# Reordering SyncE's queue in the key and value stage: key sends, transposed context pieces and the first attention fetches

### What does this kernel compute?

```python
text, ip_h = ctx[:, :end_pos], ctx[:, end_pos:]
q = split_heads(x @ w_q); k = split_heads(text @ w_k); v = split_heads(text @ w_v)
out_text = merge_heads(softmax(q @ k.T / sqrt(dh)) @ v)
# layer 0: out_ip = softmax(q @ k_ip.T / sqrt(dh) + mask) @ v_ip
# layer 1: qsem = l2norm(softmax(q @ k.T * scale) @ text); sem = qsem @ l2norm(ip_h)
#          out_ip = spatial_mask * softmax(q @ k_ip.T * scale + 0.5 * sem) @ v_ip
x = (out_text + out_ip) @ w_out + b_out + x
```

### What does the change do?

Only SyncE's program in `prepare` is edited. The sends of key rows m = 1 follow those of m = 0. The first two transposed pieces of the next batch are queued next, each behind its own wait; then the load of `e32` behind its wait for VectorE; then the other two pieces. The fetches of head pairs 0 and 1 and of the first values, which stood behind batches two and three and at the end, stand behind the value sends of the batch with index 1. The block still ends with a wait for all key sends.

```diff
                 for b in range(B):
                     send_keys(b, 0)
+                    send_keys(b, 1)
                     if b < B - 1:
+                        load_turned(b + 1, 0)
+                        load_turned(b + 1, 1)
                         sp.wait_ge(el_done, 2 * (b + 1))
                         sp.dma_start(e32[:], consts["ctx"][b + 1]).then_inc(ctx_loaded, 16)
-                    send_keys(b, 1)
-                    if b < B - 1:
-                        for kc in range(4):
-                            load_turned(b + 1, kc)
+                        load_turned(b + 1, 2)
+                        load_turned(b + 1, 3)
                     send_keys(b, 2)
                     if b < B - 1:
                         sp.wait_ge(freed[LASTF % 8], fills(b, LASTF))
                         send_v0(sp, K, VS, vaug, b)
                         send_cut_v(sp, K, VS, L, b)
-                    if b >= 2:
+                    if b == 1:
                         for m in range(3):
                             sp.wait_ge(k_sent[m], 16 * SENDS[m])
+                        sp.wait_ge(v_sent, 16 * b)
                         sp.wait_ge(L["filled_in"], 3)
                         sp.wait_ge(L["sent"][0], 16 * 8)
                         sp.wait_ge(L["sent"][1], 16 * 6)
-                        load_pair(sp, K, KS, QS, b - 2)
-                sp.wait_ge(v_sent, 16 * (B - 1))
-                load_v0(sp, K, VS, 0)
+                        for s in range(2):
+                            load_pair(sp, K, KS, QS, s)
+                        load_v0(sp, K, VS, 0)
                 sp.wait_ge(first["kb_in"], 32)
```

### What does the profiler show before the change?

How to read it: one execution, slowest core, us unless ns; L and a number is a source line. 1 busy time by engine, 2 the same in 40 slices (tenths; PEclk the granted TensorE clock), 3 DMA queues, 4 the chain that set the end, 5 groups by cost and what they waited for, 6 DMA issues and landing times. The chain is left out here.

```text
span 1514.7 us, 32039 instructions
## 1 busy us (share of the span) xinstructions
PE 1438.7 (95%) x12704; PEld 892.9 (59%) x12704; DVE 1109.8 (73%) x1571; ACT 1065.6 (70%) x1952; POOL 188.3 (12%) x397
## 2 busy tenths in 40 slices
PE   7788879999999998999999999999999999999998
PEld 5444423333333333677777777777777777777776
DVE  6776588887877878776677777777777777777742
ACT  1555558877877778776677777777777777787762
POOL 6333300001102012000011000000000000000000
PEclk9999969999999999899999999999999999999997
DMA  7476631211212212100001100110010001100000
GB/s 242 167 228 222 182 106 52 53 52 50 67 39 52 66 44 54 34 17 24 24 17 39 27 22 18 27 26 20 22 26 24 20 23 27 24 18 25 7 1 18
DMA packets 76484, 83.45 MB, mean 55 GB/s; under 512 B 18720, under 2 KB 63856, under 8 KB 75824
## 3 DMA queue, kind: packets, MB, share of 16 engines
q1 hardware_dynamic: 76336, 81.41, 19.0%
HBM read 55.26 MB, written 26.09 MB: 54 GB/s over the span
## 5 line engine op out<-in xcount | busy, mean ns | idle before, releaser
L1414 DVE TENSOR_TENSOR whole<-late,whole 128x1024 f16<-128x1024 f32 (+1 forms) x280 | 319.9, 1143 | 101.6 <-ACT whole L1254 98.4
L1140 PE MATMUL ps_v<-eh,whole 128*128 128x269 f16 x1040 | 292.9, 282 | 0.0
L1140 PE MATMUL ps_n<-eh,whole 128*128 128x269 f16 x1040 | 291.3, 280 | 0.0
L1399 DVE TENSOR_REDUCE mx<-ps_y 128x2 f32<-128x800 f32 (+2 forms) x227 | 223.7, 986 | 91.2 <-PE ps_y L1060 89.8
L1254 ACT CAST whole<-late 128x1024 f16<-128x1024 f32 (+1 forms) x280 | 275.6, 984 | 8.9
L1143 PE MATMUL ps_v<-eh,whole 128*128 128x269 f16 x960 | 269.2, 280 | 0.0
L1142 PE MATMUL ps_v<-el,whole 128*128 128x269 f16 x960 | 269.2, 280 | 0.0
L1143 PE MATMUL ps_n<-eh,whole 128*128 128x269 f16 x960 | 268.1, 279 | 0.0
L1142 PE MATMUL ps_n<-el,whole 128*128 128x269 f16 x960 | 267.9, 279 | 0.0
L1399 DVE TENSOR_REDUCE mx<-ps_x 128x2 f32<-128x800 f32 (+2 forms) x198 | 195.3, 986 | 74.7 <-PE ps_x L1060 73.2
L1399 DVE TENSOR_REDUCE mx<-ps_t 128x2 f32<-128x800 f32 (+2 forms) x215 | 211.3, 983 | 31.3 <-PE ps_t L1060 29.7
(11 more groups left out here) (428 smaller groups left out, 2050.3 us busy)
## 6 DMA issues: line engine op xcount, KB each, us to landing
e<-in_c_ctx SPq DMA_DIRECT2D x4, 1664.0 KB, 8.4
kb<-k_parts SPq DMA_DIRECT2D x80, 74.9 KB
kb<-k_parts SPq DMA_DIRECT2D x80, 74.7 KB
ctxT<-in_c_ctxT SPq DMA_DIRECT2D x12, 400.0 KB, 7.8
k_parts<-kp SPq DMA_DIRECT2D x12, 400.0 KB, 4.1
v_cols<-late SPq DMA_DIRECT2D x4, 1170.0 KB, 9.5
vb<-v_cols SPq DMA_DIRECT2D x40, 117.0 KB, 2.1
v_cols<-late SPq DMA_DIRECT2D x4, 1040.0 KB, 12.1
```

Source lines behind the costliest of these rows:

```text
L1140: pe.matmul(ps, hi, eh, start=(t == 0), stop=False)
L1399: nc.vector.tensor_reduce(mx[:, pair % 2, c, :], bank("max", pair, c)[:, :, 0:w], AX.X, ALU.max).then_inc(chunk_max, 1)
L1414: nc.vector.tensor_tensor(pl[s % 2][:, t0:t0 + w, :], ring[:, turn % EXPS, 0:w], ph[s % 2][:, t0:t0 + w, :], ALU.subtract).then_inc(low_do ...
```

### How long did it take before?

| what | value |
|---|---|
| median of three runs | 1518.61 us (1514.18 to 1518.83) |
| the profiled execution's own time | 1516.51 us |
| its span | 1514.7 us |
| PE, VectorE, ScalarE, GpSimd busy | 95%, 73%, 70%, 12% of the span |
| mean granted TensorE clock | 0.972 of full speed |
| `prepare` | about the first 188 us of the span |

### Faster or slower?

Slower: a run takes 0.53% more time than it did.

The changed kernel takes 1525.8 us (median of five runs, 1519.97 to 1526.11) where the kernel before takes 1518.61 us. The ratio is 1.0053 with a 95% interval of 1.0031 to 1.0074, so it is slower by 4.7 to 11.2 us; the medians differ by 7.2 us. The profiled execution took 1525.8 us with a span of 1524.0 us.

The account below looks back on a forecast made before the run. The first 188 us, where keys and values are made, set the attention's start at its barrier. Losses of 6, 4 and 1 us less 1 us gained made 10 us slower, 1528 us; predicted 1527 us, 1517 to 1535 us.

Parts of the forecast that it names:

- The shift of the issue: SyncE, three batch changes: context load moves back 5.5 + 2.2 less about 0.3, some 7.4 us, behind six sends and two pieces.
- The premise: SyncE's six key sends cannot start much earlier: they want GpSimd's eighth key remainder, 169.79 to 173.85 us in the last batch.
- The landing: VectorE's reductions over the context begin at 74.5 and 112.7 us, delays of 7.4 and 7.6 us, with 9.3 us to land.
- What a wait costs: VectorE's chain to the next batch's scale has slack; the three batch changes lose 6, 4 and 1 us.
- The fetches at the barrier: At the barrier before the attention, the last fetches leave SyncE's queue, priced at 1 us gained.
- The early pieces: Transposed pieces, which PE waited for before, now come early enough, giving slack at the batch changes.
- The rival: Context lands before VectorE needs it, early pieces remove about 6, 4 and 1 us of waits: about 1508 us; faster 0.12.

### Why was the prediction right?

The forecast was 1527 us, slower, and the kernel takes 1525.8 us. The main cause is that SyncE issues the next batch's context load 7.3 to 7.6 us later in each of three batches, behind six key sends and two transposed pieces, while VectorE's reduction over that context starts the chain to the next batch's scale.

- **The shift of the issue.** Forecast: 7.4 us, six sends and two pieces less about 0.3 us. Measured: 7.6 us in the first batch (57.80 to 65.39 us), and 7.3 us in each of the next two once the loss so far is taken off. The total came out because two of its terms missed in opposite ways, which is luck: the six sends were priced at 5.5 us and the two pieces at 2.2 us, but in the second batch change the sends took at most 4.4 us (from the eighth key remainder's end at 101.89 us to 106.33 us) and the pieces behind them 3.0 us. The premise held, that the sends can't start sooner: they wait for GpSimd's eighth key remainder (what is left of a key fill after its first two bf16 parts), and it ended at 101.89 us, just behind VectorE's 4.16 us subtraction (96.93 to 101.09 us). GpSimd did three remainders in 5.86 us there, of which one alone takes 0.94 us:

```profile
96.03 5.86 POOL L513 TENSOR_TENSOR kp<-res,kp 128x400 bf16<-128x400 f32 x3 [3.41 <-ACT kp L451]
102.21 0.94 POOL L513 TENSOR_TENSOR kp<-res,kp 128x400 bf16<-128x400 f32 x1 [0.32 <-ACT kp L451]
...
96.93 4.16 DVE L569 SCALAR_TENSOR_TENSOR el<-e,scales,eh 128x3072 f16<-128x3072 f32 x1
```

  The Trainium skill's page "GPSIMD Engine Reference" (section 8, Key points) says that GpSimd shares its SBUF interfaces with VectorE, with contention for VectorE instructions that have two SBUF inputs; the subtraction reads two tensors in SBUF, and this trace agrees (4.06 us for the remainder beside it in the kernel before, 0.94 us alone).

- **The landing** (the context's data in place). Forecast: VectorE's reductions over the context begin at 74.5 us and, before earlier losses are added, at 112.7 us. Measured: 74.42 us and 112.2 us (118.42 less the 6.2 us lost by then). Three waits of 7.0 to 8.8 us, 24.3 us in all, stand where there was one of 1.37 us.

- **What a wait costs.** Forecast: 6, 4 and 1 us lost at the three batch changes, since VectorE had idled for keys that came late. Measured: 6.2, 3.5 and 1.3 us, 11.0 in all from waits of 24.3 us. Idle time that was there already took up most of the rest: between the reduction and the next batch's fifth key remainder VectorE had idled 1.5, 4.0 and 7.9 us (the last is 4.70 + 1.45 + 0.97 + 0.73), and idled 0.6 us in each after the change. That the three prices came so close is in part luck, as the forecast gave only one wait out of these sums, the 4.70 us.

- **The fetches at the barrier.** Forecast: 1 us gained, since the last fetches of head pairs leave SyncE's queue there. This step missed: it was at most 0.3 us. The attention began 25.6 us after the last batch's fifth key remainder in the kernel before (162.42 to 188.03 us), 25.3 us in the changed kernel (173.38 to 198.68 us) and 25.4 us where only the fetches were moved (162.68 to 188.06 us). The barrier also waits for the last key sends to land, and in the kernel before SyncE still waited 0.2 us for that after its last fetch.

- **The early pieces.** The forecast let the transposed pieces come early enough not to hold VectorE, and they did: its first two remainders ran back to back after each change:

```profile
84.78 1.05 DVE L598 TENSOR_TENSOR res<-ps_x,kp 128x400 f32<-128x400 f32 x2
...
128.08 1.06 DVE L598 TENSOR_TENSOR res<-ps_x,kp 128x400 f32<-128x400 f32 x2
...
167.71 1.05 DVE L598 TENSOR_TENSOR res<-ps_x,kp 128x400 f32<-128x400 f32 x2
```

  They saved PE nothing, though: its idle time ahead of transposed context, weight loads included, is 38.7 us before and 38.4 us after, 38.8 us with the context issued by ScalarE, and 44.8 us with the context between the sends and the pieces. Context and pieces travel in the same few microseconds: in the median they landed 7.4 and 8.1 us after issue before, 9.0 and 7.8 us in the changed kernel, and 8.7 and 10.8 us with ScalarE's issue.

- **The rival.** The strongest way to be faster was that the context, free of the key sends, would land in time behind the first pieces. It did not: it left 7.3 to 7.6 us later and then took 9.0 us to land, where it had taken 7.4 us before (medians), and VectorE waited in all three batches.

With only the context put back ahead of the six key sends, the ratio to the kernel before was 0.9989 (0.9967 to 1.0011); with the new order alone, and the fetches at their old place, it was 1.0055 (1.0036 to 1.0075). With the context issued from ScalarE's queue, and SyncE's order left as changed, it was 1.0004 (0.998 to 1.0028). So the cause is settled: it is the load's place in SyncE's program. In that last kernel the context's issue came 7.0 us sooner than in the changed kernel (58.42 against 65.39 us), while the pieces' median landing grew from 7.8 to 10.8 us. That agrees with the Trainium skill's page "DMA: Bandwidth & Descriptors", which says under "Issuing engines are not separate DMA queues" that transfers from several engines run on the same 16 DMA engines, and that a second issuer saves issue time only.

What stays open is some 3 us. The stage is 10.7 us longer in the two profiled executions, their spans differ by 9.3 us, and the medians by 7.2 us. The interval of the ratio (4.7 to 11.2 us) holds them all. Part of those 3 us may be the granted TensorE clock, with which the runs of one kernel vary: later runs of the kernel before took 1513.66 to 1516.38 us at a mean granted clock of 0.974 or 0.975 (seven runs, median 1515.73 us), and 1519.08 to 1524.5 us at 0.970 or less (ten runs). The changed kernel took 1525.35 and 1525.8 us at 0.974 and 0.975, some 10 us more than those seven, but 1519.97 us in its one run at 0.977. Five runs can't tell whether the later stages give something back.

### What carries over to other kernels?

In a queue that issues in program order, rank transfers by when their reader is stuck without them, and not by when their places come free. A load that feeds a reduction at the head of a long serial chain goes first, even if its own wait opens last. When reordering, count the issue time of what now stands ahead (here up to 4.4 us for six sends and 3.0 to 3.2 us for two pieces), because it delays the load as surely as a wait does. If one engine's queue is busy, another engine that is free at the right moment can issue the urgent load, as ScalarE did here: the attention started at 187.43 us instead of 198.68 us.

### What was not expected of the hardware?

Issuing one and the same kind of transfer on SyncE's queue took several times as long right behind a run of sends. SyncE's timeline in the kernel after has three key fetches right behind the value sends, the next three, and three of the same kind later in the attention:

```profile
125.22 4.97 SPq L264 DMA_DIRECT2D kb<-k_parts  x3
...
130.91 1.13 SPq L264 DMA_DIRECT2D kb<-k_parts  x3
...
219.54 1.04 SPq L264 DMA_DIRECT2D kb<-k_parts  x3
```

That is about 1.7 us each and then 0.38 and 0.35 us. The context load alone took 0.35 us to issue at the head of the burst and 1.69 us right behind six key sends, but 0.5 us behind the same sends and two pieces, which had taken 1.6 us each. So what stands right behind the sends pays, and what follows pays less. Transfers in flight don't explain it alone: one of the value sends took 8.3 us to land, so it was still in flight at 130.91 us, when three fetches were issued in 1.13 us. The cause stays open. The same order can therefore cost more than the count of its transfers suggests.
